# The rounding term of softplus on GpSimd for three of four batch elements of a gated scan block

### Which function is being tuned?

```python
x_dbl = einsum('ke,bel->bkl', x_proj_w, u)
delta = softplus(einsum('er,brl->bel', dt_proj_w, dt_lo) + dt_proj_b[None, :, None])
def step(state, xs):                       # over l
    d_t, B_t, C_t, u_t = xs
    state = state * exp(d_t[..., None] * A) + (d_t * u_t)[..., None] * B_t[:, None, :]
    return state, einsum('ben,bn->be', state, C_t)
...
y = (ys + D * u) * silu(layernorm(x))
x = x + tanh(g_xattn) * y
x = x + tanh(g_ffn) * mean_of_top2_experts(layernorm(x))
```

### What was edited?

For elements 1 to 3 the two instructions that make the rounding term from e are taken by GpSimd, in a new task "soft" of its own, over the whole element at once. VectorE waits for them and for ln, and begins with ln plus the term. Element 0 stays as it was.

```diff
+        sp_rested, sp_fixed = sem("sp_rested"), sem("sp_fixed")
...
+            def soft_fix(b):
+
+                pool.wait_ge(sp_exped, parcels(b))
+                pool.wait_ge(vals_done, parcels(b - 1))
+                nc.gpsimd.tensor_scalar(sp_rest[:], sp_exp[:], 1.0, -1.0, ALU.add, ALU.add).then_inc(sp_rested, 1)
+                pool.wait_ge(sp_rested, b)
+                nc.gpsimd.tensor_tensor(sp_fix[:], sp_exp[:], sp_rest[:], ALU.subtract).then_inc(sp_fixed, 1)
...
-            run = {"rest": rest, "low": low, "residual": scale_and_bias, "choose": choose_mask, "fold": fold,
+            run = {"soft": soft_fix, "rest": rest, "low": low, "residual": scale_and_bias, "choose": choose_mask, "fold": fold,
...
                     dve.wait_ge(sp_exped, parcels(b, n))
-                    link(nc.vector.tensor_scalar(sp_rest[:, hs], sp_exp[:, hs], 1.0, -1.0, ALU.add, ALU.add))
-                    link(nc.vector.tensor_tensor(sp_fix[:, hs], sp_exp[:, hs], sp_rest[:, hs], ALU.subtract))
+                    if b:
+                        dve.wait_ge(sp_fixed, b)
+                    else:
+                        link(nc.vector.tensor_scalar(sp_rest[:, hs], sp_exp[:, hs], 1.0, -1.0, ALU.add, ALU.add))
+                        link(nc.vector.tensor_tensor(sp_fix[:, hs], sp_exp[:, hs], sp_rest[:, hs], ALU.subtract))
                     dve.wait_ge(sp_lned, parcels(b, n))
```

### Where does the old version spend its time?

One profiled execution on the slowest core, in us unless ns is written; L12 is line 12 of the kernel. 1 busy time (PEld: TensorE's weight loads), 2 busy tenths in 40 slices (PEclk: granted clock), 3 DMA queues, 4 the chain that ended last, 5 costly groups with the idle time before them and its releaser, 6 DMA issues.

```text
span 228.0 us, 2792 instructions
## 1 busy us (share of the span) xinstructions
PE 180.5 (79%) x880; PEld 99.9 (44%) x880; DVE 177.6 (78%) x286; ACT 129.8 (57%) x288; POOL 124.5 (55%) x101
## 2 busy tenths in 40 slices
PE   1965996289726887894999886699968949989993
PEld 0333672025201134451565443266534625667782
DVE  0497769989999998999798989569893867486334
ACT  2449777179723569863477972447594524234442
POOL 0133564087934967880899899667984691010000
PEclk9975898559775579978599999679995897999999
DMA  6800147713311030500000442000000000000000
GB/s 207 282 0 0 55 129 187 299 28 92 92 46 46 0 95 0 138 0 3 3 0 1 116 120 66 23 0 0 3 24 0 0 24 3 0 0 23 26 23 23
DMA packets 17214, 12.42 MB, mean 54 GB/s; under 512 B 1736, under 2 KB 16560, under 8 KB 17072
## 3 DMA queue, kind: packets, MB, share of 16 engines
q1 hardware_dynamic: 15872, 11.14, 16.4%
q10 hardware_dynamic: 1328, 1.10, 1.5%
HBM read 8.03 MB, written 4.19 MB: 54 GB/s over the span
## 4 chain that ended last, share of the span: by engine, by line
PE 36%; DVE 21%; POOL 17%; issue 16%; ACT 6%; DMA 2%; POOLq 1%; SPq 0%; DVEq 0%; ACTq 0%
PE work L1031 13%; POOL state L517 9%; DVE state L780 8%; PE work L930 6%; DVE du_ps L771 4%; PE y_ps L990 3%; PE du_ps L946 2%; PE delta_ps L946 2%; PE work L1029 2%; PE delta_ps L922 2%; PE du_ps L949 2%; DVE sp_fix L749 2%; DMA ctx<-ctxt 2%; DVE conv L729 1%; POOL mask L481 1%
## 5 line engine op out<-in xcount | busy, mean ns | idle before, releaser
L517 POOL TENSOR_TENSOR state<-state,c_rep 128x1024 f32<-128x1024 f32 x31 | 73.8, 2381 | 41.4 <-DVE state L780 41.4
L780 DVE TENSOR_TENSOR_SCAN state<-da,du_ps 128x512 f32<-128x512 f32 x64 | 77.3, 1208 | 0.0
L1031 PE MATMUL work<-ew,xnt 128*128 128x256 f32 x256 | 70.5, 407 | 0.0
L559 ACT ACTIVATE da<-delta_ps,a_neg 128x256 f32<-128x256 f32 x128 | 52.8, 470 | 24.9 <-PE delta_ps L946 23.7
L771 DVE TENSOR_TENSOR du_ps<-du_ps,b_rep 128x512 f32<-128x512 f32 x64 | 43.7, 683 | 19.1 <-PE du_ps L946 15.6
L662 ACT ACTIVATE relus<-work,mask 128x256 f32<-128x256 f32 x64 | 30.1, 473 | 47.7 <-PE work L1031 36.0
L1031 PEld LDWEIGHTS work<-ew,xnt 128*128 128x128 f32 x256 | 47.7, 207 | 9.8 <-issue 1.0
L946 PE MATMUL du_ps<-stack,spread 96*128 96x512 bf16 x60 | 27.3, 455 | 20.5 <-DVE state L780 17.9
L946 PE MATMUL delta_ps<-stack,spread 96*128 96x512 bf16 x60 | 27.2, 454 | 0.0
L990 PE MATMUL y_ps<-state,gather 128*32 128x256 f32 x256 | 25.1, 474 | 0.0
L1029 PE MATMUL work<-eb_rows,ones 128*128 128x256 bf16 x64 | 18.6, 291 | 6.7 <-ACT relus L662 6.7
(11 more groups left out here) (98 smaller groups left out, 207.3 us busy)
## 6 DMA issues: line engine op xcount, KB each, us to landing
turn<-parts SPq DMA_DIRECT2D x9, 256.0 KB, 2.6
stack<-turn SPq DMA_DIRECT2D x18, 128.0 KB, 2.9
ew<-ew_in SPq DMA_DIRECT2D x1, 2048.0 KB, 8.4
xs<-x_in ACTq DMA_DIRECT2D x1, 1024.0 KB, 8.2
out<-x SPq DMA_DIRECT2D x8, 128.0 KB, 1.7
turn<-parts SPq DMA_DIRECT2D x6, 128.0 KB, 1.9
stack<-turn SPq DMA_DIRECT2D x12, 64.0 KB, 2.0
ctx<-ctxt SPq DMA_DIRECT2D x2, 256.0 KB, 4.9
```

Source lines behind the costliest of these rows:

```text
L517: nc.gpsimd.tensor_tensor(strips, strips, c_wide, ALU.mult).then_inc(scaled, 1)
L559: ins = nc.scalar.activation(da[:, m % DA_RING, cols], delta_ps[:, m % 2, cols], ACT.Exp, scale=a_neg[:, at:at + 1])
L780: nc.vector.tensor_tensor_scan(state[:, m // NU % RING, cols], da[:, m % DA_RING, :], du_ps[:, m % DU_RING, :], 0.0, ALU.mult, ALU.add).th ...
L1031: ins = nc.tensor.matmul(ps, xnt[:, b, t, k, :], ew[:, k, cols], start=False, stop=(k == 1))
```

### How long did it take before?

| | before |
|---|---|
| median of 3 runs | 229.17 us (227.7 to 230.24) |
| profiled execution, its own time | 229.94 us |
| its span | 228.0 us |
| TensorE busy | 180.5 us (79%) |
| VectorE busy | 177.6 us (78%) |
| ScalarE busy | 129.8 us (57%) |
| GpSimd busy | 124.5 us (55%) |
| chain that ended last | PE 36%, DVE 21%, POOL 17%, issue 16% |

### What did the forecast say?

VectorE was taken to carry the chain, with TensorE waiting for it. Element 1's -1.3 us and losses of +0.9 and +0.8 us at elements 2 and 3 gave +0.4 us on 229.2: 229.6 us, range 227.6 to 232.2.

### What happened to the run time?

New time over old: 1.0149, so slower.

The changed kernel took 232.78 us (median of 4 runs, 231.54 to 233.41) against 229.44 us for the kernel before (227.7 to 230.24): ratio 1.0149, 95% interval 1.0076 to 1.0223. It is slower by 3.3 us. Each ratio in this document is an estimate from the fast executions alone, without those in a slower state that any kernel shows at times, so it need not equal the quotient of the medians printed beside it.

The account below looks back on a forecast made before the run.

Parts of the forecast that it names:

- a gain at element 1: Element 1, ln plus the term: starts at 37.7 instead of 40.87, but only two bare instructions go, about 1.1 to 1.4 us.
- two small losses: Elements 2 and 3: the term is ready later than VectorE began ln plus the term before, 0.6 to 1.2 us each.
- the price of the tensor_scalar: GpSimd's tensor_scalar behind its multiply at elements 2 and 3: put at 0.6 to 1.25 us, no row having a price.
- TensorE's expert matmuls were to hide a part at element 3: Element 3: TensorE's expert matmuls hide a part of the 0.6 to 1.2 us loss; the sum counts +0.8 us there.
- The prediction's own case for a slower end: GpSimd's tensor_scalar takes 2.4 us like its double-width multiply, adding 1.2 to 1.8 us at both elements, ending near 232.5 us.
- A smaller error: the multiply: GpSimd's multiply by C at element 2, starting at 61.79: about 2.36 us without VectorE beside it; the same at element 3.
- VectorE's old 3.2 us for the term: VectorE's rounding term costs about 3.2 us per element, over 2 us of it waiting for GpSimd.
- two SBUF operands as the mark of all that is held: VectorE instructions whose two operands lie in SBUF run until GpSimd's multiply ends: 2.57 and 2.72 us instead of 0.4 and 0.69.
- GpSimd takes the multiply first: Elements 2 and 3: GpSimd takes its multiply first in program order, then tensor_scalar and subtraction; term ready near 66.3 at element 2.

### Why was the prediction wrong?

The prediction was no change: 229.6 us, at most 232.2, with +0.4 us as the sum of a gain at element 1 and two small losses. The kernel took 232.78 us, 3.3 us more than before.

**The main cause.** At elements 2 and 3 VectorE stands idle for 5.5 us each until GpSimd has the rounding term. GpSimd first finishes its multiply by C, which starts with the end of VectorE's scan and takes 2.7 us, then takes 1.93 us for the tensor_scalar and 1.26 us for the subtraction. Ln plus the term starts 6.1 us after the scan, where it started 3.8 us after it before. That moved the next scan by 2.28 us at element 2 and by 2.31 us at element 3; with the 0.64 us gained at element 1 these make 3.9 us, and the medians differ by 3.3. (The two traced executions, with mean granted clocks of 0.843 before and 0.874 after, differ by 1.7 us.) With elements 2 and 3 alone on GpSimd the kernel was slower by 2.8% (1.9 to 3.7%); with element 1 alone it was not slower (ratio 0.9959, 0.9914 to 1.0005).

**The step that failed: the price of the tensor_scalar.** The prediction put 0.6 to 1.25 us, since no row had it at this size, and so 0.6 to 1.2 us of loss at each of elements 2 and 3, of which TensorE's expert matmuls were to hide a part at element 3. Nothing of it was hidden up to the next scan there, and the tensor_scalar takes 1.92 to 1.95 us, more than GpSimd's subtraction of two tensors of the same shape (1.26 us). With the tensor_scalar left out and all else kept, the scans behind the preparation of elements 2 and 3 moved by 0.04 and 0.05 us instead of 2.3, and the kernel took 224.6 us, 1.65% less than before (0.9 to 2.4%). The prediction's own case for a slower end, 2.4 us for this instruction and 232.5 us, named the right instruction; that its time came so near is partly luck, since it had the price too high and the two errors below not at all. The upper bound of the price should have been the widest neighbour, not the nearest. The Trainium skill (GPSIMD Engine Reference, 4.1 Engine selection) calls one-input work on GpSimd roughly line-rate and two-input work about twice slower than VectorE. For two inputs the trace agrees (1.26 us against VectorE's 0.69); for this one-input instruction with two operations per element it does not (1.93 us against VectorE's 0.40).

**A smaller error: the multiply.** The prediction took 2.36 us for GpSimd's multiply, once VectorE's two instructions no longer ran beside it. It stayed at 2.7 us at elements 2 and 3: another VectorE instruction with two SBUF operands, the gate of z, starts 0.16 us before it and was left where it was; before, too, it started 0.17 us ahead of the multiply. In the run without the tensor_scalar, ln plus the term started 0.16 us ahead of the multiply at element 1, and there the multiply took 2.71 us. That is 0.35 us more of wait at each element. Moving the gate was not tried.

**Element 1: right in sign, half the size.** Predicted -1.1 to -1.4 us, measured -0.64. The term was ready at 38.05 us, not at 37.2, again by the tensor_scalar. The multiply started at 38.01, just ahead of ln plus the term at 38.14, which it held for 2.77 us. Without the tensor_scalar ln plus the term started first, the instruction behind it was held instead, and the gain was 1.18 us.

**What held.** Most of VectorE's old 3.2 us for the term was waiting behind GpSimd's multiply, so removing it could give little; the VectorE instruction with two SBUF operands that comes next was held in turn. The prediction gave two SBUF operands as the mark of all that is held; but VectorE's tensor_scalar, held for 2.57 us before, reads one tensor alone. That GpSimd takes the multiply first was right too, but it is not the whole cause: with the term moved ahead of the multiply the wait fell to 3.2 and 2.2 us, the held instruction took 2.77 us instead of 0.69, and the kernel was still 1.6% slower (0.8 to 2.5%). The Trainium skill (SBUF — State Buffer, Who interferes with whom) says that a VectorE instruction with two SBUF inputs contends with a GpSimd instruction that reads SBUF, that the shared port pair is an exclusive lock, and that issue order decides who blocks. The trace agrees for the multiply: 2.77 us for an instruction of 0.69 us, started 0.13 us after it.

**What it was not.** GpSimd's 9.3 us more work shows no cost by itself: with delta of elements 2 and 3 two units later the kernel with the change took 230.32 us and the one without it 231.16 us. The later place costs 3.3 us of its own (231.16 against 227.86 us), so it is no mend.

**What stays open.** The run without the tensor_scalar gained 3.3 us by the medians, about 1.5 us more than the 1.75 us that its chain shows up to scan 30, the first behind element 3's preparation. In its trace TensorE had 2.4 GHz from 107 to 113 us, where the kernel before had 1.2 GHz (granted 1.00 against 0.50), and another 1.5 us were gained between scans 33 and 34, at 111 to 114 us. Its four runs had a mean granted clock of 0.885 to 0.901, against 0.84 to 0.894 in 13 runs of the kernel before; the two runs of the kernel before on record with 0.894 took 226.6 us, 2.0 us more than 224.6. This fits the clock, but that the clock is the reason was not tested, nor what sets it.

### What carries over to other kernels?

Work moved to an idle engine is priced by when that engine can begin and how long its own form of the instruction takes, not by what the busy engine sheds; for a form that no row shows, let the range reach up to the price of the dearest neighbour. Where two engines hold each other, removing the held instruction can pass the hold on to the next one that is of the same kind; look for that one first. A task that another engine does in parallel must be ready before it is asked for, and moving the asking later can cost more than it gives: here it cost 3.3 us.

### What did the runs show of the hardware?

GpSimd's tensor_scalar with two operations on 128x512 float32 took 1.92 to 1.95 us with VectorE out of its way (2.37 us once, when VectorE's gate of z had started just before it); its subtraction of two tensors took 1.26 us, and 1.03 us with the same tensor as both operands. VectorE's tensor_scalar of the same work took 0.4 us where it started 0.16 us ahead of the multiply, and 2.57 us where it started 0.42 us behind it. A GpSimd instruction queued right behind the one that VectorE waited for began first: with the term ahead of the multiply, the multiply began 0.14 us before VectorE's waiting instruction at element 2 and 0.13 us at element 3, and held it for 2.77 us. GpSimd's tensor_scalar did not hold VectorE in the one case on record: in that same run the gate of z, with two SBUF operands, started 0.45 us into it at element 3 and took 0.71 us.
